# Four graph layers on one core: node stages in chunks, scans that begin at zero, backward messages summed in place

## The chip, the cores and the metric

The kernel runs on one core of a Trainium2 chip. The metric is the device time of one execution in microseconds (us). Engines by their names in the profile: PE is the matrix engine (PEld its weight loads), DVE the vector engine, ACT the scalar engine, POOL the GpSimd engine, SP the engine that here only issues DMAs. An engine works through its own instructions in order and waits for others through semaphores; DMAs run on 16 DMA engines beside them.

## The reference

12,500 nodes with 32 features, 200,000 edges (`src`, `dst`), the edges sorted by `dst`. Four layers stand one after the other, each reading `h = relu(layernorm(x))` and adding to `x`:

```python
h = norm(x); x = x + relu(concat(h, mean_by_dst(h[src])) @ W + b)                 # layer 0
h = norm(x); x = x + h + (softmax_by_dst(q[dst].k[src]) weighted sum of v[src]) @ Wo   # layer 1, 4 heads
h = norm(x); x = x + mlp_n(concat(sum_by_dst(mlp_f(h[dst], h[src], attr)),
                                  sum_by_src(mlp_b(h[src], h[dst], attr))))        # layer 2
h = norm(x); x = x + mean over 4 heads of (softmax_by_src(leaky(a_src + a_dst)) weighted sum of (h @ w)[dst]) + bias
```

So each layer has an edge part (fetch a row per edge, sum over the edges of a node) and a node part (take each node's sum, a small matrix product, add to x, normalise, prepare what the next edge part fetches).

## The kernel before

The edges lie as 128 partitions by 1,568 columns (`NC`), first sorted by destination, later by source too. Nodes lie as 128 partitions by 98 blocks (`NB`), padded to 104.

**Passes.** An edge pass goes over the columns in 28 pieces of 56 (`CW`, `PC`). POOL issues one indirect DMA per column that fetches 128 rows from a table in DRAM by the edges' other end (`got`, `l1got`, `comb`, `l3got`), 1,568 per pass. VectorE sums along each partition with scans: `state = mask * state + value`, one scan per feature (`sum_scans`, L672, and the loops at L996 and L1019), with the mask zero where a new node starts. A scan's first state is the last column of the piece before, handed over in a small tile (`tail`, `ncar`, `tailb`) as the scan's initial operand; in the first piece it is the constant 0.0. SP stores the running sums to DRAM by piece. Layer 2 has two passes' worth of indirect DMAs, since it also scatters its backward messages (`flow`).

**After each pass** a fix joins the sums that cross a partition (`SumFix`, `SoftFix`), then `put_ends` (L678) has POOL fetch each node's finished sum with 98 indirect DMAs, 128 nodes each. The node part is then a row of blocks, each over all 98 node blocks and each closed by a barrier of all engines: VectorE prepares the rows, `node_mm` (L708) multiplies (PE transposes, ACT copies, PE multiplies, VectorE adds into `Xs`; PE, ACT and VectorE work on different steps at once), `normalise` (L903) makes `Hs`, and another `node_mm` makes the tables of the next pass. Only then does POOL spread the next pass's row of each node over the edge array, again 98 indirect DMAs (L956, L1230), and begin the next pass. After layer 3 the result is stored from `Xs` in one DMA and a rest (L1498, L1499).

**Between layers 2 and 3** stands the backward sum: SP loads the scattered messages piece by piece (`came`, 56 columns of 34 floats, three buffers), VectorE sums them by source into a second tile (`total`, two buffers), and SP stores that to `back2` (L1349 to L1398). POOL meanwhile fetches the ends of the forward sums, then waits for the sums of the backward ones (`s_order1`).

**Order of the work.** It is written out by hand, one instruction stream per engine. A `Scope` that closes has POOL clear its semaphores (L71) behind a barrier, and POOL passes a drain at the end of each block.

Of the kernel before, what the change touches and what calls it, by code (L numbers as in the profile page):

```python
# [4 lines left out]
F32 = mybir.dt.float32  # L5
# [35 lines left out]
def gnn_kernel(nc, x, src, dst, edge_attr, W0, b0, Wq, Wk, Wv, Wo, W1f, b1f, W2f, b2f, W1b, b1b, W2b, b2b,  # L41
               W1n, b1n, W2n, b2n, w3, fc_w, fc_b, bias3, out):
    ctx = ExitStack()
    with ctx:
# [335 lines left out]
        b3r = sb("b3r", [1, 4, D], F32)  # L380
# [5 lines left out]
        def load_weights(act):  # L386
# [25 lines left out]
            load(b3r[0:1, :, :], bias3.unsqueeze(0).unsqueeze(1).to_broadcast([1, 4, D]))  # L412
# [295 lines left out]
        def node_mm(name, c, units, W, view, weights, bias, put, hidden=None):  # L708


            per = min(4, 512 // W)
            steps = -(-units // per)
            turned = [sb(f"{name}turned{u}", [P, per * P], F32, c) for u in range(2)]
            hid = [sb(f"{name}hid{u}", [P, per * P], F32, c) for u in range(2)] if hidden else turned
            s_tr, s_in, s_h, s_hr, s_mm, s_out = (sem(name + n) for n in ("tr", "in", "h", "hr", "mm", "out"))

            def size(s):
                return min(per, units - s * per)

            with nc.Block() as block:  # L720
                @block.tensor
                def _(pe):
                    for t in range(steps + 2):
                        if t < steps:
                            if t >= 2:
                                pe.wait_ge(s_in, t - 1)
                            for j in range(size(t)):
                                ins = pe.transpose(psum[t % 2][:, j * P:(j + 1) * P], view(t * per + j), ident[:, :])  # L728
                            ins.then_inc(s_tr, 1)
                        h = t - 1  # L730
                        if hidden and 0 <= h < steps:
                            pe.wait_ge(s_in, h + 1)
                            if h >= 2:
                                pe.wait_ge(s_hr, h - 1)
                            pe.matmul(psum[2 + h % 2][:, 0:size(h) * P], hidden[0][:, :], turned[h % 2][:, 0:size(h) * P], start=True, stop=True)\
                              .then_inc(s_h, 1)
                        o = t - 2
                        if 0 <= o < steps:
                            n = size(o)
                            pe.wait_ge(s_hr if hidden else s_in, o + 1)  # L740
                            if o >= 2:
                                pe.wait_ge(s_out, o - 1)
                            bank = psum[4 + o % 2]
                            if bias is not None:
                                pe.matmul(bank[:, 0:n * W], ones[0:1, :], bias[:, 0:n * W], start=True, stop=False, skip_group_check=True)  # L745
                            for j in range(n):
                                ins = pe.matmul(bank[:, j * W:(j + 1) * W], hid[o % 2][:, j * P:(j + 1) * P], weights, start=bias is None,  # L747
                                                stop=True, skip_group_check=True)
                            ins.then_inc(s_mm, 1)

                @block.scalar
                def _(act):
                    for t in range(steps + 1):
                        if t < steps:
                            if t >= 2:
                                act.wait_ge(s_h if hidden else s_mm, t - 1)
                            act.wait_ge(s_tr, t + 1)
                            act.activation(turned[t % 2][:, 0:size(t) * P], psum[t % 2][:, 0:size(t) * P], ACT.Copy).then_inc(s_in, 1)
                        h = t - 1
                        if hidden and 0 <= h < steps:  # L760
                            if h >= 2:
                                act.wait_ge(s_mm, h - 1)
                            act.wait_ge(s_h, h + 1)
                            act.activation(hid[h % 2][:, 0:size(h) * P], psum[2 + h % 2][:, 0:size(h) * P], ACT.Relu, bias=hidden[1][:, 0:1])\
                               .then_inc(s_hr, 1)

                @block.vector
                def _(dve):
                    for s in range(steps):
                        dve.wait_ge(s_mm, s + 1)  # L770
                        put(dve, s * per, size(s), psum[4 + s % 2][:, 0:size(s) * W]).then_inc(s_out, 1)
# [98 lines left out]
        with Scope() as c:  # L870
# [5 lines left out]
            with nc.Block() as block:  # L876
                @block.gpsimd
                def _(pool):
                    fix.pool(pool)
                    put_ends(pool, sums0, 0, lambda b: ends[:, b, :], s_ends0)  # L880
# [644 lines left out]
```

## Time and profile before

| | us |
|---|---|
| median of 3 runs (lowest, highest) | 14,025.32 (14,010.37, 14,027.51) |
| the profiled execution's own time | 14,021.11 |
| its span, first to last instruction | 14,019.3 |

How to read the rows. The page's first part gives an engine's busy time and its share of the span. The view of windows gives for one stretch (us from the span's start) its length, each engine's busy time with the number of its instructions, the granted clock of TensorE as a share of full speed, the mean busy share of the 16 DMA engines (it passes 1 where packets of one engine overlap) and GB/s. The view of waits names an engine and the line whose instruction waited, who released it, the total, the number of waits and the longest. Groups by line give line, engine, operation, tile written and tiles read, shapes, count, then busy time in all, mean ns of one, and the idle time of the engine before them. Neighbouring scans overlap in time, so what one costs is busy time over count, not its mean duration. The timeline gives start, duration, engine, line and operation. `q` behind an engine's name marks its sequencer.

### The profile page before, as it was taken

What the parts mean: (1) busy time and instruction counts of PE and PEld (TensorE: products, weight loads), DVE (VectorE), ACT (ScalarE), POOL (GpSimd) and SP (SyncE); (2) the same over time, 40 slices, a digit from 0 to 9 for tenths busy, and PEclk for the clock granted to TensorE, in tenths of its full rate; (3) what the DMA queues carried; (4) which work ended last, traced back from release to release, by engine and by line L of the source; (5) the groups of instructions that cost most, each with busy time, mean ns of one, the idle gap of its engine ahead of it and who ended that gap; (6) DMA issues with size and microseconds to landing.
All of it is one profiled execution on the core that took longest, in us unless ns stands there. A gap on an engine that the chain in (4) does not pass through costs nothing. (4 is left out here: it accounts for less than half of the span.)

```text
span 14019.3 us, 93708 instructions
## 1 busy us (share of the span) xinstructions
PE 5475.0 (39%) x26613; PEld 3895.1 (28%) x26940; DVE 5074.0 (36%) x16503; ACT 2297.9 (16%) x6585; POOL 9829.8 (70%) x10211
## 2 busy tenths in 40 slices
PE   8888885266663200000024655555455310000002
PEld 6776664144442100000012333333233200000002
DVE  7655453355553133333211010101010242655552
ACT  0433332144442000000011111111111000000000
POOL 0777777777777577777667777777777636777773
PEclk9555555677776555555555555555555555555555
DMA  0222221222221122222111111111111233222221
GB/s 12 60 58 50 53 50 46 82 56 56 58 56 36 31 55 55 55 55 55 31 34 33 27 33 27 33 27 33 27 33 24 73 103 32 68 71 72 72 72 49
DMA packets 902039, 685.58 MB, mean 49 GB/s; under 512 B 670168, under 2 KB 827992, under 8 KB 894360
## 3 DMA queue, kind: packets, MB, share of 16 engines
q1 hardware_dynamic: 571948, 487.82, 11.8%
q0 software_dynamic: 326560, 191.43, 8.3%
q8 instruction: 223, 3.65, 0.1%
q14 instruction: 288, 2.36, 0.1%
q10 hardware_dynamic: 3020, 0.32, 0.0%
HBM read 373.74 MB, written 305.14 MB: 48 GB/s over the span
## 5 line engine op out<-in xcount | busy, mean ns | idle before, releaser
L572 POOL DMA_INDIRECT rec<-slot,place x1568 | 1585.4, 1011 | 855.6 <-issue 460.2
L824 POOL DMA_INDIRECT got<-table,far x1568 | 1515.4, 966 | 494.8 <-issue 477.4
L965 POOL DMA_INDIRECT l1got<-table,far x1568 | 1496.4, 954 | 500.5 <-issue 500.5
L1247 POOL DMA_INDIRECT flow<-message,turn x1568 | 1503.7, 959 | 488.5 <-issue 477.6
L965 POOL DMA_INDIRECT l3got<-table,far x1568 | 1481.8, 945 | 499.8 <-issue 499.8
L1239 POOL DMA_INDIRECT comb<-table,far x1568 | 1481.7, 945 | 477.7 <-issue 477.7
L1055 PE MATMUL banks<-fix_diag,ones 128*128 128x512 f32 x4 | 4.1, 1141 | 4315.3 <-DVE fix_diag L1079 4315.3
L1055 PEld LDWEIGHTS banks<-fix_diag,ones 128*128 128x128 f32 x4 | 1.0, 311 | 4316.0 <-DVE fix_diag L1079 4316.0
L1318 PE MATMUL banks<-ident,comb 128*80 128x128 f32 x1568 | 393.1, 407 | 1917.4 <-DMA comb<-table,far 1917.4
L1272 DVE COPY message<-far 128x56 int32<-128x56 int32 x28 | 7.4, 263 | 3047.3 <-DMA flow<-message,turn 3047.3
L361 PE MATMUL banks<-rank0base,rank0Of 128*128 128x98 f32 x3136 | 1045.6, 440 | 0.0
L1318 PEld LDWEIGHTS banks<-ident,comb 128*80 128x80 f32 x1568 | 288.6, 202 | 1972.6 <-issue 1940.3
L361 PEld LDWEIGHTS banks<-rank0base,rank0Of 128*128 128x128 f32 x3136 | 818.6, 320 | 0.0
L1021 DVE TENSOR_TENSOR_SCAN l3out<-banks,tail,l3out 128x56 f32<-128x56 f32 x3564 | 804.9, 311 | 1.0
L361 PE MATMUL banks<-rank1base,rank1Of 128*128 128x98 f32 x3136 | 771.1, 335 | 0.0
L1333 PE MATMUL banks<-w,hid 128*128 128x64 f32 x3136 | 740.0, 414 | 0.0
L1333 PEld LDWEIGHTS banks<-w,hid 128*128 128x128 f32 x3136 | 668.1, 314 | 242.4 <-issue 242.4
L1324 PE MATMUL banks<-feat,wflow 80*128 80x512 f32 x784 | 722.7, 1023 | 0.0
L361 PEld LDWEIGHTS banks<-rank1base,rank1Of 128*128 128x128 f32 x3136 | 602.0, 238 | 0.0
L1289 ACT ACTIVATE feat<-banks 80x512 f32<-80x512 f32 x392 | 232.5, 593 | 2059.0 <-PE banks L1318 2057.5
L1123 DVE TENSOR_TENSOR l1near<-l1near,l1got 128x1792 f32<-128x1792 f32 x28 | 57.0, 2036 | 1287.0 <-DMA l1got<-table,far 1287.0
L358 PE MATMUL banks<-rank1B,rank1A 128*128 128x98 bf16 x1568 | 411.2, 262 | 188.0 <-ACT rank1base L320 160.8
(313 smaller groups left out, 13396.5 us busy)
## 6 DMA issues: line engine op xcount, KB each, us to landing
sums<-l3out SPq DMA_DIRECT2D x28, 3808.0 KB, 11.4
rank0row<-lows SPq DMA_DIRECT2D x56, 896.0 KB
rank1row<-lows SPq DMA_DIRECT2D x56, 896.0 KB
sums<-l1out SPq DMA_DIRECT2D x28, 1120.0 KB, 4.2
spread<-zeros SPq DMA_DIRECT2D x126, 224.0 KB
came<-flow SPq DMA_DIRECT2D x28, 952.0 KB, 6.7
rec<-slot,place POOLq DMA_INDIRECT x1568
got<-table,far POOLq DMA_INDIRECT x1568
```

The source lines that it names most:

```text
L358: pe.matmul(psum[0][:, 0:NB], A[:, :, j], B[:, :, j], start=False, stop=False, skip_group_check=True)\
L361: pe.matmul(R, self.Of[h % 2][:, j, :], self.base[n % 2][:, :], start=True, stop=False, skip_group_check=True)
L572: pool.indirect_dma_start(rec, bass.IndirectOffsetOnAxis(ap=place[u][:, j:j + 1], axis=0), slots[u][:, j, :], None).then_inc(s_put[u], 16)
L824: pool.indirect_dma_start(got[i % 3][:, j, :], None, table0, bass.IndirectOffsetOnAxis(ap=far[0][:, i * CW + j:i * CW + j + 1], axis=0))\
L965: pool.indirect_dma_start(self.gots[i % 2][:, j, :], None, self.table, bass.IndirectOffsetOnAxis(ap=far[self.k][:, i * CW + j:i * CW + j + ...
L1021: ins = dve.tensor_tensor_scan(out[:, :, f], self.fall[u][:, :, h], out[:, :, f], 0.0 if i == 0 else tail[:, f:f + 1], ALU.mult, ALU.add)
L1239: pool.indirect_dma_start(comb[i % 2][:, j, 0:D], None, table2, bass.IndirectOffsetOnAxis(ap=far[0][:, i * CW + j:i * CW + j + 1], axis=0))\
L1247: pool.indirect_dma_start(flow, bass.IndirectOffsetOnAxis(ap=turn[:, at:at + 1], axis=0), message[(i - 1) % 2][:, j, :], None).then_inc(s_ ...
L1289: act.activation(feat[t % 2][:, :], psum[t % 2][0:FW, :], ACT.Copy).then_inc(s_feat, 1)
L1318: ins = pe.transpose(psum[t % 2][0:FW, j * P:(j + 1) * P], comb[u][:, t % PG * GC + j, :], ident[:, :])
L1324: pe.matmul(psum[2 + h % 2][:, :], wflow[:, :], feat[h % 2][:, :], start=True, stop=True).then_inc(s_hidden, 1)
L1333: ins = pe.matmul(bank[:, j * 2 * D:(j + 1) * 2 * D], hid[o % 2][:, j * P:(j + 1) * P], w2[:, :], start=False, stop=True, skip_group_check ...
```

## The change

Four parts.

- **Node stages in chunks.** `node_mm` and `normalise` of the node parts go. A class `NodeStage` takes their place: 98 node blocks in 13 chunks of 8, in one block per stage. `put_ends_by_chunk` issues the same 98 fetches, each chunk with a semaphore of its own from a ring of four; VectorE waits for one chunk, prepares it (`feed`), PE transposes, ACT copies, PE multiplies, VectorE adds, then normalises the chunk before it, and PE, ACT and VectorE make its part of the next pass's tables (`second`). PSUM and the turned rows have one buffer, so a chunk's product waits until the chunk before is added. `put_spread_by_chunk` has POOL spread a chunk once it is ready, and SP stores the tables, at the end the result too, chunk by chunk.
- **The block ends after the spread.** A scope of its own holds the next pass, so a barrier and POOL's clearing of semaphores now stand between spread and pass; SP waits there for all spread rows to land.
- **Scans begin from zero.** Every scan of sums has 0.0 as initial operand. In pieces after the first, one instruction (in the passes of layers 1 and 3 up to three) adds carry times mask to the first column before the scans.
- **Backward sum in place.** 14 pieces of 112 columns in four buffers; the scans write over the messages they read, and SP stores from the same tile, 32 of every 34 floats. A load into a buffer waits until the store from it has landed. Some small work for layer 3 (`prod`, `col`, `w3a`, `exists`) moves ahead of the loop.

The diff, cut to its core:

```diff
-        def sum_scans(dve, to, of, mask, i, carry):
-
+        def sum_scans(dve, link, to, of, mask, i, carry):
+
+            if i:
+                link(dve.scalar_tensor_tensor(of[:, 0, 0:D], carry, mask[:, 0:1], of[:, 0, 0:D], ALU.mult, ALU.add))
             for f in range(D):
-                ins = dve.tensor_tensor_scan(to[:, :, f], mask, of[:, :, f], 0.0 if i == 0 else carry[:, f:f + 1], ALU.mult, ALU.add)
+                ins = dve.tensor_tensor_scan(to[:, :, f], mask, of[:, :, f], 0.0, ALU.mult, ALU.add)
             return ins
...
+        CB = 8
+        CHUNKS = -(-NB // CB)
...
+        def put_ends_by_chunk(pool, sums, k, to, steps):
+
+            for t, (landed, earlier_ones, these) in enumerate(steps):
+                if earlier_ones:
+                    pool.wait_ge(landed, earlier_ones)
+                for b in range(real(t).start, real(t).stop):
+                    pool.indirect_dma_start(to(b), None, sums, bass.IndirectOffsetOnAxis(ap=lasti[k][:, b:b + 1], axis=0))\
+                        .then_inc(landed, 16)
+
+        def put_spread_by_chunk(pool, to, k, rows, ready, done):
+
+            for t in range(CHUNKS):
+                pool.wait_ge(ready, t + 1)
+                for b in range(real(t).start, real(t).stop):
+                    pool.indirect_dma_start(to, bass.IndirectOffsetOnAxis(ap=firsti[k][:, b:b + 1], axis=0), rows[:, b, :], None)\
+                        .then_inc(done, 16)
...
+            def pe(self, pe):
+                for t in range(CHUNKS + 1):
+                    if t < CHUNKS:
+                        n = wide(t) // self.per
+                        pe.wait_ge(self.s_fed, t + 1)
+                        for j in range(n):
+                            unit = self.fed[t % 2][:, j * self.per:(j + 1) * self.per, :].rearrange("p r f -> p (r f)")
+                            ins = pe.transpose(psum[j // 4][:, j % 4 * P:(j % 4 + 1) * P], unit, ident[:, :])
+                        ins.then_inc(self.s_tr, 1)
+                        pe.wait_ge(self.s_turned, t + 1)
+                        if self.hidden:
+                            pe.matmul(psum[2][:, 0:n * P], self.hidden[0][:, :], self.turned[:, 0:n * P], start=True, stop=True)\
+                              .then_inc(self.s_hid, 1)
+                            pe.wait_ge(self.s_rect, t + 1)
+                        if t:
+                            pe.wait_ge(self.s_x, t)
...
+                        for j in range(n):
+                            ins = pe.matmul(psum[3][:, j * self.W:(j + 1) * self.W], self.hid[:, j * P:(j + 1) * P], self.weights,
+                                            start=self.bias is None, stop=True, skip_group_check=True)
+                        ins.then_inc(self.s_mm, 1)
...
+            def dve(self, dve, link, feed, add, put=None):
+
+                for t in range(CHUNKS + 2 if self.second else CHUNKS + 1 if self.norm else CHUNKS):
+                    if t < CHUNKS:
+                        dve.wait_ge(self.steps[t][0], self.steps[t][2])
+                        if t >= 2:
+                            dve.wait_ge(self.s_tr, t - 1)
+                        feed(dve, link, t, self.fed[t % 2]).then_inc(self.s_fed, 1)
...
+                    if t < CHUNKS:
+                        dve.wait_ge(self.s_mm, t + 1)
+                        add(dve, padded(t), psum[3][:, 0:wide(t) // self.per * self.W]).then_inc(self.s_x, 1)
+                    if normed:
+                        dve.wait_ge(self.s_dev, h + 1)
+                        link(dve.reciprocal(self.scale[:, 0:m], self.dev[:, 0:m]))
+                        link(dve.tensor_tensor(Hs[:, at, :], Hs[:, at, :], self.scale[:, 0:m].unsqueeze(2).to_broadcast([P, m, D]), ALU.mult))
+                        dve.tensor_scalar(Hs[:, at, :], Hs[:, at, :], 0.0, None, ALU.max).then_inc(self.s_norm, 1)
...
+                def _(sp):
+                    for t in range(CHUNKS):
+                        sp.wait_ge(node0.ready, t + 1)
+                        sp.dma_start(by_node(query)[:, real(t), :], qs[:, real(t), :]).then_inc(s_tables1, 16)
+                        sp.dma_start(by_node(table1)[:, real(t), :], kv[:, real(t), :]).then_inc(s_tables1, 16)
+                    sp.wait_ge(s_tables1, 32 * CHUNKS)
+                    sp.wait_ge(s_spread1, 16 * NB)
...
+                    put_ends_by_chunk(pool, sums0, 0, lambda b: ends[:, b, :], node0.steps)
+                    put_spread_by_chunk(pool, spread, 0, qs, node0.ready, s_spread1)
...
-                    for i in range(PC + 2):
-                        if i < PC:
-                            if i >= 3:
-                                sp.wait_ge(s_scanb, i - 2)
-                            sp.dma_start(came[i % 3][:, :, :], by_edge(flow, i)).then_inc(s_came[i % 3], 16)
+                    for i in range(BC + 2):
+                        if i < BC:
+                            if i >= BR:
+                                sp.wait_ge(s_keptb[i % BR], kept_back(i - BR))
+                            sp.dma_start(came[i % BR][:, :, :], stretch(flow, i)).then_inc(s_came[i % BR], 16)
                         if i >= 2:
                             sp.wait_ge(s_sumsb, i - 1)
-                            sp.dma_start(by_edge(back2, i - 2), total[i % 2][:, :, :]).then_inc(s_keptb[i % 2], 16)
+                            sp.dma_start(stretch(back2, i - 2), came[(i - 2) % BR][:, :, 0:D]).then_inc(s_keptb[(i - 2) % BR], 16)
...
+                    for i in range(BC):
+                        dve.wait_ge(s_came[i % BR], (i // BR + 1) * 16)
...
-                            dve.wait_ge(s_keptb[i % 2], i // 2 * 16)
-                        mask = psum[2][:, 0:CW]
-                        link(dve.tensor_copy(mask, keep[1][:, piece(i)]))
-                        sum_scans(dve, total[i % 2], came[i % 3], mask, i, tailb).then_inc(s_scanb, 1)
+                        mask = psum[2][:, 0:BW]
+                        link(dve.tensor_copy(mask, keep[1][:, at]))
+                        sum_scans(dve, link, rows, rows, mask, i, tailb[:, :]).then_inc(s_scanb, 1)
                         dve.wait_ge(s_scanb, i + 1)
-                        link(dve.tensor_copy(tailb[:, :], total[i % 2][:, CW - 1, :]))
+                        link(dve.tensor_copy(tailb[:, :], rows[:, BW - 1, 0:D]))
...
+                    if i:
+                        start = self.fall[u][:, 0, :]
+                        dve.tensor_tensor(tail[:, 0:W].rearrange("p (h f) -> p h f", h=HEADS), tail[:, 0:W].rearrange("p (h f) -> p h f", h=HEADS),
+                                          start.unsqueeze(2).to_broadcast([P, HEADS, FW]), ALU.mult)
+                        link(dve.tensor_tensor(tail[:, W:W + HEADS], tail[:, W:W + HEADS], start, ALU.mult))
+                        link(dve.tensor_tensor(out[:, 0, 0:W + HEADS], out[:, 0, 0:W + HEADS], tail[:, 0:W + HEADS], ALU.add))
                     for f in range(W + HEADS):
                         h = f // FW if f < W else f - W
-                        ins = dve.tensor_tensor_scan(out[:, :, f], self.fall[u][:, :, h], out[:, :, f], 0.0 if i == 0 else tail[:, f:f + 1],
-                                                     ALU.mult, ALU.add)
+                        ins = dve.tensor_tensor_scan(out[:, :, f], self.fall[u][:, :, h], out[:, :, f], 0.0, ALU.mult, ALU.add)
```

How it moves instructions. On POOL, between the fetch of layer 0's sums (`ends`) and the first fetch of layer 1's pass (`l1got`), in the kernel before:

```order
L697 DMA sums<-fix_row,fixi 200832x32
L681 DMA ends<-sums,lasti 128x32 x98
L876 UNCONDITIONAL_BRANCH
L68 UNCONDITIONAL_BRANCH
L71 ISA x9
L67 UNCONDITIONAL_BRANCH
L1133 UNCONDITIONAL_BRANCH
L956 DMA spread<-qs,firsti 200832x32 x98
L959 DMA qfirst<-query,near 128x32
L965 DMA l1got<-table,far 128x64 x1568
```

and in the changed one:

```order
L699 DMA sums<-fix_row,fixi 200832x32
L744 DMA ends<-sums,lasti 128x32 x98
L752 DMA spread<-qs,firsti 200832x32 x98
L1181 UNCONDITIONAL_BRANCH
L68 UNCONDITIONAL_BRANCH
L71 ISA x18
L67 UNCONDITIONAL_BRANCH
L1230 UNCONDITIONAL_BRANCH
L1016 DMA qfirst<-query,near 128x32
L1022 DMA l1got<-table,far 128x64 x1568
```

The spread stands right behind the ends, and the block's end with its clears (L71) stands behind the spread instead of ahead of it.

On SP, the first loads and stores of the backward sum, before:

```order
L1355 DMA came0<-flow 128x1904
L1355 DMA came1<-flow 128x1904
L1355 DMA came2<-flow 128x1904
L1358 DMA back2<-total0 128x1792
L1355 DMA came0<-flow 128x1904
L1358 DMA back2<-total1 128x1792
L1355 DMA came1<-flow 128x1904
L1358 DMA back2<-total0 128x1792
L1355 DMA came2<-flow 128x1904
```

and changed, where one load has 112 columns and the store's shape is 112 rows of 32 floats per partition instead of 1,792 floats in one run:

```order
L1492 DMA came0<-flow 128x3808
L1492 DMA came1<-flow 128x3808
L1492 DMA came2<-flow 128x3808
L1495 DMA back2<-came0 128x112x32
L1492 DMA came3<-flow 128x3808
L1495 DMA back2<-came1 128x112x32
L1492 DMA came0<-flow 128x3808
L1495 DMA back2<-came2 128x112x32
L1492 DMA came1<-flow 128x3808
```

On VectorE, the end of a piece in layer 3's pass (scans are listed under the name of their operand form), before:

```order
L1011 TENSOR_TENSOR l3arg<-l3out 128x220
L1012 TENSOR_TENSOR l3arg<-l3arg,banks 128x224
L1014 COPY peak<-l3out 128x4
L1446 TENSOR_TENSOR l3out<-l3got,banks 128x56x128
L1021 SCALAR_TENSOR_TENSOR l3out<-banks,tail,l3out 128x56 x132
L1024 COPY tail<-l3out 128x132
```

and changed, with the three instructions ahead of the 132 scans that no longer read `tail`:

```order
L1070 TENSOR_TENSOR l3arg<-l3arg,banks 128x224
L1072 COPY peak<-l3out 128x4
L1569 TENSOR_TENSOR l3out<-l3got,banks 128x56x128
L1079 TENSOR_TENSOR tail<-tail,banks 128x128
L1081 TENSOR_TENSOR tail<-tail,banks 128x4
L1082 TENSOR_TENSOR l3out<-l3out,tail 128x132
L1085 SCALAR_TENSOR_TENSOR l3out<-banks,l3out 128x56 x132
L1087 COPY tail<-l3out 128x132
```

The value is weighed as before (`l3out<-l3got,banks`), then come the three, then the scans.

## Rows read from the trace of the kernel before

**Rows 1.** Page, part 1: busy time of each engine over the span.
```profile
PE 5475.0 (39%) x26613; PEld 3895.1 (28%) x26940; DVE 5074.0 (36%) x16503; ACT 2297.9 (16%) x6585; POOL 9829.8 (70%) x10211
```

**Rows 2.** Windows: two stretches between passes; columns as the first line names.
```profile
core 0: us, PE busy (x) PEld busy (x) DVE busy (x) ACT busy (x) POOL busy (x), PEclk, DMA share, GB/s
4468.40:4831.60 363.20, 75.23 (x261) 50.56 (x260) 49.80 (x83) 16.59 (x41) 190.96 (x199) 0.53 0.13 22
11114.80:11727.80 613.00, 54.80 (x296) 38.54 (x296) 278.00 (x1105) 22.33 (x35) 286.85 (x299) 0.54 0.43 96
```

**Rows 3.** Waits of POOL: who it waited for, us, times, longest.
```profile
POOL spread L956 <- PEq L1128: 109.1, 1, 109.1
POOL spread L956 <- PEq L1447: 92.1, 1, 92.1
POOL spread L1230 <- POOLq L906: 44.3, 1, 44.3
POOL fix_b_row L695 <- DVEq L1400: 120.9, 1, 120.9
```

**Rows 4.** Groups by line of POOL: the node stages' gathers and spreads.
```profile
L681 POOL DMA_INDIRECT ends<-sums,lasti x294 | 277.6, 944 | 93.1 <-issue 88.6 <-DMA sums<-fix_row,fixi 4.5
L956 POOL DMA_INDIRECT spread<-qs,firsti x98 | 93.9, 959 | 138.7 <-PEq L1128 109.1 <-issue 29.6
```

**Rows 5.** Timeline of POOL at a boundary, its drain, the last end fetched.
```profile
11113.76 0.96 POOL L1247 DMA_INDIRECT flow<-message,turn  x1 [0.31 <-issue]
11128.06 0.98 POOL L695 DMA_INDIRECT fix_f_row<-sums,fixi  x1 [13.34 <-ACTq L1348]
...
L1206 POOLq DRAIN  x1: 9194/9194/9194, 11116.1 to 11116.1; - x1
...
13900.52 0.94 POOL L681 DMA_INDIRECT ends<-sums,lasti  x1 [0.30 <-issue]
```

**Rows 6.** Groups of VectorE by shape: scans with and without a carry tile.
```profile
L1021 DVE TENSOR_TENSOR_SCAN l3out<-banks,tail,l3out 128x56 f32<-128x56 f32 x3564 | 804.9, 311 | 1.0
L1021 DVE TENSOR_TENSOR_SCAN l3out<-banks,l3out 128x56 f32<-128x56 f32 x132 | 21.8, 246 | 0.0
L675 DVE TENSOR_TENSOR_SCAN total<-banks,tailb,came 128x56 f32<-128x56 f32 x864 | 197.4, 311 | 1.0
L675 DVE TENSOR_TENSOR_SCAN total<-banks,came 128x56 f32<-128x56 f32 x32 | 5.4, 244 | 0.0
```

**Rows 7.** Windows: backward sum; output store; three message loads; 144-byte rows stored.
```profile
11134.00:11380.30 246.30, 1.66 (x7) 1.57 (x8) 237.49 (x1054) 0.00 (x0) 93.53 (x99) 0.50 0.61 213
14007.60:14016.50 8.90, 0.00 (x0) 0.00 (x0) 0.00 (x0) 0.00 (x0) 0.00 (x0) 0.50 1.57 180
11128.30:11136.40 8.10, 0.00 (x0) 0.00 (x0) 2.15 (x12) 0.00 (x0) 1.72 (x2) 0.50 0.95 365
11630.70:11660.00 29.30, 0.00 (x0) 0.00 (x0) 0.00 (x0) 0.00 (x0) 22.29 (x24) 0.50 1.52 62
```

**Rows 8.** Chain of waits at the end, one step; then lines there.
```profile
13924.11 1.84 PE banks L747 x8
13925.96 0.91 PE banks L728 x4
13926.86 0.72 PE banks L745 x2
...
L758 ACT ACTIVATE n3bturned<-banks 128x512 f32<-128x512 f32 x24 | 14.3, 598 | 212.6 <-PE banks L728 149.3 <-PE banks L747 63.3
L1492 DVE TENSOR_TENSOR ends<-ends,den 128x12544 f32<-128x12544 f32 x1 | 13.2, 13224 | 0.0
```

**Rows 9.** Groups by line of POOL: indirect DMAs beside and without bf16 VectorE work.
```profile
L572 POOL DMA_INDIRECT rec<-slot,place x1568 | 1585.4, 1011 | 855.6 <-issue 460.2 <-DMA slot<-in_edge_attr_dram 378.0 <-DVE place L302 17.4
L965 POOL DMA_INDIRECT l3got<-table,far x1568 | 1481.8, 945 | 499.8 <-issue 499.8
```

More of the change, by code:

```diff
@@ L706, in dve @@
                 dve.tensor_tensor(self.row[:, :], self.row[:, :], bank[:, 0:D], ALU.add).then_inc(self.ready, 1)
[L708 to L771, printed above, removed]
@@ new lines, in gnn_kernel, with real, wide, padded @@
+        CB = 8
+        CHUNKS = -(-NB // CB)
+        def real(t):
+            return slice(t * CB, min((t + 1) * CB, NB))
+        def wide(t):
+            return min(CB, NB - t * CB + 2)
+        def padded(t):
+            return slice(t * CB, t * CB + wide(t))
+        class Ends:
+            def __init__(self):
+                self.ring, self.total = [pool_sem(f"ends_ring{u}") for u in range(4)], [0] * 4
+            def plan(self):
+                steps = []
+                for t in range(CHUNKS):
+                    u, n = t % 4, real(t).stop - real(t).start
+                    steps.append((self.ring[u], self.total[u], self.total[u] + 16 * n))
+                    self.total[u] += 16 * n
+                return steps
@@ L904, in normalise, with __init__ @@
-        def normalise(name, c):
-            norm = Norm(name, c)
-            with nc.Block() as block:
-                @block.vector
-                def _(dve):
-                    link = chained(dve, "chain_" + name)
-                    norm.dve_first(dve, link)
-                    norm.dve_second(dve, link)
-                @block.scalar
-                def _(act):
-                    norm.act(act)
         class SoftPass:
-            def __init__(self, name, c, k, NW, GW, FW, table, spread_d, sums, first, rows, first_rows, stores):
+            def __init__(self, name, c, k, NW, GW, FW, table, spread_d, sums, first, first_rows, s_spread):
@@ L921, in __init__ @@
                 self.k, self.NW, self.GW, self.FW, self.W = k, NW, GW, FW, HEADS * FW
-                self.table, self.spread_d, self.sums, self.rows, self.first_rows, self.stores = table, spread_d, sums, rows, first_rows, stores
+                self.table, self.spread_d, self.sums, self.first_rows, self.s_spread = table, spread_d, sums, first_rows, s_spread
                 ring = lambda n, shape: [sb(f"{name}{n}{u}", shape, F32, c) for u in range(2)]
@@ L954, in pool @@
             def pool(self, pool):
-                for b in range(NB):
-                    pool.indirect_dma_start(self.spread_d, bass.IndirectOffsetOnAxis(ap=firsti[self.k][:, b:b + 1], axis=0),
-                                            self.rows(b), None).then_inc(self.s_spread, 16)
-                pool.wait_ge(self.s_table, 16 * len(self.stores))
                 pool.indirect_dma_start(self.first[:, :], None, self.first_rows,
@@ L1154, in _ @@
                     fix.pool(pool)
-                    put_ends(pool, sums1, 0, lambda b: ends[:, b, :], s_ends1)
+                    put_ends_by_chunk(pool, sums1, 0, lambda b: ends[:, b, :], node1.steps)
+                    put_spread_by_chunk(pool, spread, 0, Hs, node1.ready, s_spread2)
                 @block.tensor
@@ new lines, in _ @@
+                    for a in range(2):
+                        link(dve.tensor_tensor(prod[:, :, :], w3r[:, :, :], fcr[:, a:a + 1, :].to_broadcast([P, HEADS, D]), ALU.mult))
+                        link(dve.tensor_reduce(col[:, a, :], prod[:, :, :], X, ALU.add))
+                    for r in range(4):
+                        rows = slice(r * D, (r + 1) * D)
+                        dve.tensor_copy(w3a[rows, r * 2 * HEADS:(r + 1) * 2 * HEADS], col[rows, :, :].rearrange("p a h -> p (a h)"))
+                    link(dve.memset(keep[1][:, 0:1], 0.0))
```

386 lines of the change are left out of this document (241 added, 145 removed).

## Prediction

> **What bounds the kernel now.** I read the busy shares first, then POOL's waits, then windows around the places where POOL waits. POOL is busy for 70% of the span, and no other engine for more than 39% [rows 1]. Its indirect DMAs are issued back to back: 98 ends are 0.944 us each and 88.6 us of issue over three groups of 98, so 0.944 + 0.30 = 1.25 us from one to the next, and 122.3 us for 98 [rows 4]. While POOL issues, the other engines have time to spare; the end moves only where POOL stands still, or after its last DMA. The long waits are four: 109.1 us between layers 0 and 1, 44.3 between 1 and 2, 92.1 between 2 and 3, each in front of the spread, and 120.9 us in front of the join of the backward sums [rows 3]. The first window shows that: in 363 us between two passes POOL works 191, VectorE 50, ACT 17; the second, from the last flow to the spread of layer 3 and the backward sum in it, has 287 of 613 [rows 2]. The fifth place is the end. POOL's last end is fetched at 13,900.52 + 0.94 = 13,901.5 us [rows 5], and the span closes at 14,019.3: 117.8 us in which the last node part and the store run by themselves.
>
> The sum is made against the profiled execution: its own time 14,021.1, its span 14,019.3, 4.2 below the median of the runs, 14,025.3.
>
> **Three node stages.** The waits in front of the spreads go if a chunk's node work is ready by the time POOL comes back for it. POOL fetches a chunk of 8 in 8 x 1.25 = 10 us, needs 122.3 us for all ends, and then another 123.5 us for the spread (0.959 + 29.6/98, times 98) [rows 4]; the last chunk is spread last. So with a period P per chunk the last is ready about 12.4 + 14 P after the first end is issued (a fetch and a landing, 13 chunks, one round for normalising), and has until 122.3 + 12 x 9.98 - 5 = 237: P may be 16. What P is: the whole wait of 109.1 us held a product, a normalisation and a second product for all 13 chunks, 8.4 us each [rows 3], with engines side by side. If nothing overlapped, PE 75.2, VectorE 49.8 and ACT 16.6 us of the window make 141.6 / 13 = 10.9 us [rows 2], and some 4 us of hand-offs between engines are my estimate on top: 15. Either is under 16, so I take the three waits as gone.
>
> What is late next is the block's end, which was ahead of the spread, inside the wait, and is now between spread and pass, with twice the clears. Where such an end lies between two DMAs of POOL, the trace has 13.34 us from the last flow to the first fix, of which POOL's drain is 9.2 [rows 5]; a landing of 4.5 / 3 = 1.5 us [rows 4] is in it. I take 12 per boundary (bounds 9 and 16). Queued behind it are the pass's first fetches on POOL, and all of the pass waits for them. SP's wait for the spread's landing ends inside POOL's drain. The tables' stores, 13 per table, start earlier than before; of the 29.3 us in which the 144-byte rows were stored [rows 7] a thirteenth, 2.3 us, is left behind the last chunk, beside the drain. (109.1 - 12) + (44.3 - 12) + (92.1 - 12) = **-209.5 us**.
>
> **Backward sum.** Before, VectorE set it: busy 237.5 of 246.3 us while the DMA engines were at 0.61 [rows 7]. 28 pieces of scans are 202.8 us [rows 6], the rest 34.7 / 28 = 1.2 per piece. No row has a scan of 112 columns. It can't be under that of 56, 0.169, and hardly over twice that, 0.338; I take 0.28, nearer to twice. With 1.9 us of small work per piece VectorE needs 14 x (32 x 0.28 + 1.9) = 152 us (178 by the upper end). But the store now reads rows of 128 bytes out of 136, 14,336 of them per piece, where it read one run per partition. The nearest row is the store of the result, also 128-byte rows: 180 GB/s; loads in long runs make 365 [rows 7]. A store of 1.835 MB is then 10.2 us, a load of 1.95 MB 5.3. They share the 16 engines, so from the first store, near 11,148, 14 x 10.2 + 11 x 5.3 = 201 us follow: 11,349, with a landing and some 9 us for the 98 gathers beside them 11,360, where it was 11,380: **-20 us**. So the bound moves from VectorE to DMA, and the price per row decides. Its ends: rows cost nothing extra, VectorE-bound, -77; or as the 144-byte rows at 62 GB/s [rows 7], 144 / 62 x 16 = 37 ns per row and engine, 33 us per store, about +320.
>
> The one row on short rows shows half the rate of long runs. The Trainium skill (DMA: Bandwidth & Descriptors, Why small descriptors are slow) states a fixed overhead of about 3 cycles per packet and 32 bytes of metadata per descriptor. For 128 bytes in 32-byte beats that is 4 / 7 of full rate, by it 208 GB/s, an estimate, and the store would be 14 x 1.4 = 19 us cheaper in all; trace and rule agree that short rows cost, and differ by 15% in how much.
>
> **Scans from zero.** With a carry tile a scan is 804.9 / 3564 = 0.226 us, without 21.8 / 132 = 0.165: 61 ns less [rows 6]. POOL sets the passes' pace, so this counts only in the last piece of a pass, behind POOL's last fetch. There it is 132 x 0.061 = 8.0 us in layer 3, less some 0.9 for the three added instructions (an estimate: three small ones at 0.3), so 7.1; 1.4 and 1.7 by the same working for the 36 and 32 scans of layers 1 and 0: **-10.2 us**. Elsewhere it is hidden behind POOL; were that cover gone, it would still be a gain.
>
> **The end.** The last ends are fetched from 13,901.5 - 122.3 = 13,779.2; the first chunk is there 10 + 1.5 later, 13,790.7. One buffer of PSUM and of turned rows, and VectorE's order (feed, then wait for the product), make a chunk's steps a chain: PE 1.84 + 0.91 + 0.72 = 3.47 per 4 units, twice, 6.9; ACT 2 x 0.598 = 1.2; the product with the weights of 8 of 98 blocks 13.2 x 8 / 98 = 1.1 [rows 8]; with three small instructions ahead of it, the add and hand-offs (1.8, an estimate) **11 us**, over POOL's 10. Twelve chunks and a last of half width end at 13,790.7 + 12 x 11 + 5.5 = 13,928.2. The result's store was 8.9 us [rows 7]; its last thirteenth with its landing is 2.4, the close 14,019.3 - 14,016.5 = 2.8: 13,933.4, **-85.9 us**. If the chain takes 9 or 13 us, it is 20 to 25 off.
>
> Sum: -209.5 - 20 - 10.2 - 85.9 = -325.6; 14,021.1 - 325.6 + 4.2 = 13,699.7, **13,700 us**.
>
> **Rivals.**
> - B, short rows cost nothing in the store, since the DRAM side is one run. VectorE bounds the backward sum, -77 instead of -20: 13,640. Against it: 180 GB/s.
> - C, POOL's DMAs get slower where VectorE now works beside them. For it: the DMAs of the first stage, beside VectorE, take 1,011 ns against 945 [rows 9]. 66 ns x 7 groups of 98 = 45 us: 13,745. Against it: those 945 are themselves beside VectorE's scans. The Trainium skill (SBUF — State Buffer, SBUF: two separate sides) has VectorE and GpSimd share a port pair under an exclusive lock, which keeps GpSimd from writing descriptors while VectorE is in a 2-port mode; the 1,011 agree in sign, the 945 show that not all VectorE work does it.
> - D, a short row costs 20 ns per engine, between the 11.4 ns that 180 GB/s makes (128 / 180 x 16) and 37. Stores of 18 us, 14 x 18 + 59 = 311 from 11,148: 11,469 with the rest, +88 where I have -20: 13,800.
> - E, they cost the 37 ns: the backward sum +320, which eats all else, 14,040, no change.
> - F, the slower side: chunks do not keep up. Each goes through PE, ACT and VectorE and back with one buffer, and every hand-off is in the chain. Over P = 16 the three stages pay 14 us per us of P, the end 12.5 from 11 on. All gains are gone at P = 21 (3 x 70 + 125 = 335); at 24 it is 3 x 112 + 162 = 498: 14,200, slower. Against it: 15 is already the sum with nothing side by side.
>
> **Numbers.** My case 0.60, B 0.12, C 0.12, D 0.10, E 0.03, F 0.03. The range 13,620 to 13,800 holds my case with its bounds (boundaries -9 to +12, the chain of the end about 25 either way), B and C, and half of D. A measurement of this kernel tells 0.2%, 28 us, from no change: faster 0.94 (my case and B to D), same 0.03 (E), slower 0.03 (F).
>
> **What would show it.** Right: POOL's waits in front of the spreads under 1 us; a gap of 10 to 15 between the last spread and the first fetch of the next pass; in the backward sum a DMA share near 1 and VectorE below 0.8 busy, with SP's stores near 10 us; scans of the passes at 0.165 us; the span's close about 32 us behind POOL's last end. Wrong: waits of 10 us or more inside a spread (F), gathers near 1 us in the node stages (C), VectorE over 0.95 busy in the backward sum (B), or a backward sum that ends after 11,400 on the old clock (D, E).

## The result, and the profile after

The changed kernel takes 13,697.28 us in the median of 4 runs (13,695.44 to 13,712.40), the kernel before 14,024.65: a ratio of 0.9771, 95% interval 0.9754 to 0.9788. The forecast was 13,700. The profiled execution has a span of 13,693.9 us where it was 14,019.3: 325.4 less.

Page of the changed kernel, part 1 (columns as in [rows 1]):

```profile
PE 5626.4 (41%) x26901; PEld 3939.9 (29%) x26901; DVE 4633.8 (34%) x16778; ACT 2301.3 (17%) x6620; POOL 9825.9 (72%) x10211
```

POOL has the same 10,211 instructions and the same busy time; only its idle time went. VectorE lost 440 us of work, more than the whole gain, and that is not where the gain is from.

Waits of POOL in the changed kernel, the lines that answer to [rows 3]:

```profile
POOL spread L752 <- issue: 89.7, 294, 0.3
POOL fix_b_row L697 <- DMA back<-came: 107.9, 1, 107.9
POOL fix_row L697 <- POOLq L67: 14.5, 1, 14.5
POOL afirst L1016 <- PEq L1570: 12.4, 1, 12.4
POOL qfirst L1016 <- PEq L1225: 11.6, 1, 11.6
POOL hfirst L1339 <- POOLq L67: 11.5, 1, 11.5
```

All 294 spreads wait 0.3 us, for nothing but issue: the three long waits in front of them are gone. In their place are 11.6, 11.5 and 12.4 us in front of the first fetch of the next pass. The wait for the backward sums is still there, 107.9 us where it was 120.9, and its releaser is now a DMA, the store, where it was VectorE.

Groups by line, the answers to [rows 4] and [rows 6]:

```profile
L744 POOL DMA_INDIRECT ends<-sums,lasti x294 | 278.7, 948 | 93.1 <-issue 88.7 <-DMA sums<-fix_row,fixi 4.4
L752 POOL DMA_INDIRECT spread<-qs,firsti x98 | 93.9, 958 | 29.9 <-issue 29.9
...
L1085 DVE TENSOR_TENSOR_SCAN l3out<-banks,l3out 128x56 f32<-128x56 f32 x3696 | 611.4, 252 | 1.0
L677 DVE TENSOR_TENSOR_SCAN came<-banks,came 128x112 f32<-128x112 f32 x448 | 127.5, 367 | 0.5
```

POOL's fetches and spreads take what they took (948 and 958 ns, were 944 and 959), though VectorE now works beside them. A scan of 56 columns from zero is 611.4 / 3696 = 0.165 us, one of 112 columns 127.5 / 448 = 0.285.

Windows of the backward sum: all its scans; one store; one load.

```profile
11006.00:11214.00 208.00, 0.00 (x0) 0.00 (x0) 145.97 (x525) 0.00 (x0) 92.61 (x98) 0.50 1.19 227
11052.50:11064.00 11.50, 0.00 (x0) 0.00 (x0) 10.08 (x37) 0.00 (x0) 8.76 (x10) 0.50 1.30 176
11063.00:11069.50 6.50, 0.00 (x0) 0.00 (x0) 1.53 (x6) 0.00 (x0) 4.75 (x6) 0.50 0.99 322
```

VectorE is busy for 146 of 208 us, the DMA engines at 1.19, where they had 237 of 246 and 0.61 [rows 7]: the bound has moved from the one to the other. A store takes 11.5 us.

Timelines of the end: POOL's last end, then VectorE, where two chunks of the last stage follow each other.

```profile
13668.89 0.94 POOL L744 DMA_INDIRECT ends<-sums,lasti  x1 [0.30 <-issue]
...
13652.67 0.42 DVE L880 TENSOR_TENSOR Xs<-Xs,banks 128x256 f32<-128x256 f32 x1 [8.00 <-PE banks L799]
13653.00 0.17 DVE L1598 TENSOR_SCALAR den<-ends 128x32 f32<-128x32 f32 x1
13653.84 1.22 DVE L1601 TENSOR_TENSOR n_fed<-ends,banks 128x1024 f32<-128x1024 f32 x1
13663.06 0.42 DVE L880 TENSOR_TENSOR Xs<-Xs,banks 128x256 f32<-128x256 f32 x1 [8.01 <-PE banks L799]
```

From one add to the next it is 13,663.06 - 13,652.67 = 10.4 us, of which VectorE stands 8.0 waiting for PE. The span closes at 13,693.9, 24 us behind the last end, where it was 117.8 [rows 5].

### The profile page after: what moved, and what is told of

It reads as the page before. It is cut to its first block and busy times, and to the rows that moved or that the text cites. A ratio compares the mean times of both kernels' runs of the same rounds, so it can differ in the third digit from the quotient of the medians.

```text
span 13693.9 us, 94084 instructions
## 1 busy us (share of the span) xinstructions
PE 5626.4 (41%) x26901; PEld 3939.9 (29%) x26901; DVE 4633.8 (34%) x16778; ACT 2301.3 (17%) x6620; POOL 9825.9 (72%) x10211
## 5 line engine op out<-in xcount | busy, mean ns | idle before, releaser
L342 PE MATMUL banks<-earlier,identb 128*128 128x512 bf16 x784 | 425.4, 543 | 722.3 <-DVE rank1O L298 557.0
L1085 DVE TENSOR_TENSOR_SCAN l3out<-banks,l3out 128x56 f32<-128x56 f32 x3696 | 611.4, 252 | 1.0
## 6 DMA issues: line engine op xcount, KB each, us to landing
sums<-l3out SPq DMA_DIRECT2D x28, 3808.0 KB, 11.4
```

The costliest lines, as they stand in the source:

```text
L342: pe.matmul(bank[:, :], identb[:, :], earlier[:, :, :].rearrange("p c e -> p (c e)"), start=True, stop=False, skip_group_check=True)
L1085: ins = dve.tensor_tensor_scan(out[:, :, f], self.fall[u][:, :, h], out[:, :, f], 0.0, ALU.mult, ALU.add)
```

## Experiments

Each kernel is the changed one with the edit shown. Kernels were run in three groups, each on one chip beside the kernel before, whose medians there were 14,033.0 (e1 to e4), 14,032.5 (e5 to e8) and 14,027.3 (e9, e10); so ratios are compared across groups, and waits rather than times. `...` in an edit stands for lines left out; A, B and C are the theories of the run's own expectation, not the prediction's rivals.

**e1_own_tile**: the scans write to a tile of their own, and the messages have two buffers instead of four.

```diff
-            BW, BR = 2 * CW, 4
+            BW, BR = 2 * CW, 2
...
-sp.dma_start(stretch(back2, i - 2), came[(i - 2) % BR][:, :, 0:D])
+sp.dma_start(stretch(back2, i - 2), total[i % 2][:, :, :])
...
-sum_scans(dve, link, rows, rows, mask, i, tailb[:, :])
+sum_scans(dve, link, total[i % 2], rows, mask, i, tailb[:, :])
```

> The changed kernel with one difference: the scans of the backward sum write to tiles of their own (total, two buffers of 112 columns), so each store reads one run of 14,336 bytes per partition instead of 112 rows of 128 bytes; the message tiles have two buffers, which is all that fits. Theory A, the short rows of the store set the backward sum: VectorE sets it instead, 14 pieces of 10.9 us = 152, and POOL's wait in front of the backward join falls from 107.9 to about 35 us, the time from 13,697 to about 13,625 (-70). Rival B, the hand-over of message buffers (a load that waits for the store from the same buffer) sets it: with two buffers in place of four it gets no better, within 10 us of 13,697 or above. Rival C, the bytes moved set it: no change.

Measured: 13,635.49, ratio 0.9717 (0.9703 to 0.9730). The wait, and the window over the backward sum:

```profile
POOL fix_b_row L697 <- DVEq L1558: 43.1, 1, 43.1
...
11022.00:11189.00 167.00, 2.07 (x8) 1.85 (x8) 152.43 (x541) 0.00 (x0) 92.83 (x99) 0.50 0.86 304
```

As A has it: VectorE is busy for 152 of 167 us and the releaser again. The wait is 8 us above the 35 expected.

**e2_whole_rows**: in place, but with whole rows.

```diff
-back2 = dram("back2", [ER + P, D], F32)
+back2 = dram("back2", [ER + P, MW], F32)
...
-sp.dma_start(stretch(back2, i - 2), came[(i - 2) % BR][:, :, 0:D])
+sp.dma_start(stretch(back2, i - 2), came[(i - 2) % BR][:, :, :])
```

> The changed kernel with one difference: back2 has rows of 34 floats, and the store in place writes whole rows of the message tile, one run of 15,232 bytes per partition; four buffers and the load's wait for the store stay as they are. The 98 gathers and the join of backward ends fetch rows of 136 bytes. Theory A (short rows): as with a tile of its own, the wait in front of the backward join falls to 35 to 40 us, time about 13,625. Rival B (the wait of a load for the store of its buffer): the period of 17 us per piece stays, no change. Rival C (bytes): 6% more bytes stored, no change or a few us more.

Measured: 13,636.34, ratio 0.9715 (0.9702 to 0.9728).

```profile
POOL fix_b_row L697 <- DMA back<-came: 31.4, 1, 31.4
...
11018.00:11175.40 157.40, 2.07 (x8) 1.85 (x8) 151.75 (x542) 0.00 (x0) 92.81 (x98) 0.50 0.87 332
```

More bytes, the same buffers and the same wait of a load for a store, and 76.5 us less wait: B and C fall. VectorE is busy for 152 of 157 us. The medians of e1 and e2 fell by 62 and 61 us against the changed kernel's result, not by the 64.8 and 76.5 of the waits: both profiles have another wait, of 11.5 and 11.7 us, that the changed kernel's has not (last section).

**e3_half_rows**: the same bytes in twice as many rows.

```diff
-sp.dma_start(stretch(back2, i - 2), came[(i - 2) % BR][:, :, 0:D])
+for half in (slice(0, D // 2), slice(D // 2, D)):
+    sp.dma_start(stretch(back2, i - 2)[:, :, half], came[(i - 2) % BR][:, :, half])
```

> The changed kernel with one difference: each store of the backward sum is made as two, of 16 floats per row each, so the same bytes go in twice as many rows of 64 bytes. Theory A, a short row has a price of its own (about 12.5 ns on one of the 16 engines, whatever its bytes): a store takes 22.4 us instead of 11.2, a piece 28 instead of 17, the backward sum 157 us more, time about 13,850. Rival C, the price is by the byte: no change, 13,697.

Measured: 13,843.96 (one run). The wait, and SP's queue (start, duration):

```profile
POOL fix_b_row L697 <- DMA back<-came: 237.8, 1, 237.8
...
11134.62 15.66 SPq L1496 DMA_DIRECT2D back<-came  x2
11150.33 10.64 SPq L1492 DMA_DIRECT2D came<-flow  x1
11161.01 15.06 SPq L1496 DMA_DIRECT2D back<-came  x2
```

A piece takes 11,161.0 - 11,134.6 = 26.4 us where it took 17, the wait is 130 longer (157 expected). Taking off the 5.5 us that a load had of the 17, a store goes from 11.5 to 20.9: 1.8 times for twice the rows and the same bytes. So most of the price is the row's; that each store is also two DMAs here, and what that costs, no run separates. By the Trainium skill (DMA: Bandwidth & Descriptors, Why small descriptors are slow) a row of 64 bytes would be 2 beats and about 3 cycles, 5 against 7 for 128 bytes, so 1.4 times, an estimate; the measurement, 1.8, decides: here the fixed part is larger than that, unless the second DMA made it so.

**e4_alone**: no overlap of POOL with the stages.

```diff
-    pool.wait_ge(ready, t + 1)
+    pool.wait_ge(ready, CHUNKS)
...
+    if t == 0:
+        for s, _, total in self.steps[-4:]:
+            dve.wait_ge(s, total)
...
-        dve.wait_ge(self.steps[t][0], self.steps[t][2])
```

> The changed kernel with the overlap of POOL and the node stages taken out: VectorE waits for all 98 ends before the first chunk, and POOL waits for the last chunk before the spread. So POOL's wait in front of each spread, and the time behind the last end, are what 13 chunks take by themselves. Theory A, a chunk is a chain of hand-overs of about 10 us in itself (10.4 in the last stage, 11.2 between layers 2 and 3, read from the changed kernel's trace): waits of about 140 us between layers 0 and 1, 80 between 1 and 2, 150 between 2 and 3, 136 at the end instead of 24; in all +480, about 14,175, slower than the unchunked kernel before; the whole gain of the node stages is then overlap. Rival B, the 10 us in the changed kernel are POOL's pace and a chunk by itself takes no longer than a thirteenth of the block-wise stage (8.4 us): waits of 109, 44 and 92 and some 110 at the end: +330, about 14,025.

Measured: 14,158.35 (one run). POOL's waits, its last end and the span:

```profile
POOL spread L752 <- DVE t L1486: 148.7, 1, 148.7
POOL spread L752 <- DVE kv L1182: 124.7, 1, 124.7
POOL spread L752 <- DVE Hs L874: 67.4, 1, 67.4
...
14019.33 0.95 POOL L744 DMA_INDIRECT ends<-sums,lasti  x1 [0.30 <-issue]
...
span 14156.6 us, 93718 instructions
```

124.7, 67.4, 148.7, and 136.3 behind the last end. Each is more than the block-wise stage took (109.1, 44.3, 92.1 [rows 3] and 117.8), 114 us in all. In chunks the node work is slower; the gain is the overlap alone. A holds, with its first two waits 15 and 13 us too long.

**e5_spread_last**: chunks of ends along with the stage, the spread behind all of it.

```diff
-    pool.wait_ge(ready, t + 1)
+    pool.wait_ge(ready, CHUNKS)
```

> The changed kernel with half of the overlap: the node stage runs along with the fetch of the ends, but POOL waits for the last chunk before the first spread. With the chunks alone measured at 124.7, 67.4 and 148.7 us (9.6, 5.2 and 11.4 per chunk), theory A, either overlap hides what fits under POOL's 10 us per chunk: waits of 15 to 20 us between layers 0 and 1, some 10 between 1 and 2, 30 to 40 between 2 and 3, +60 in all, about 13,760. Rival B, only the overlap with the spread hides the stage, since chunks that land one by one are no earlier than all of them: waits as with the stage alone, 125, 67 and 149, about 14,035.

Measured: 13,780.67 (one run).

```profile
POOL spread L752 <- DVE t L1484: 37.3, 1, 37.3
POOL spread L752 <- DVE kv L1180: 24.5, 1, 24.5
POOL spread L752 <- DVE Hs L872: 10.8, 1, 10.8
```

72.6 us of waits instead of 340.8: the overlap with the fetch of the ends hides four fifths by itself, and the overlap with the spread, in the changed kernel, the rest. B falls. What the overlap with the spread would hide alone no run shows.

**e6_carry**: the scans take the carry again.

```diff
-            if i:
-                link(dve.scalar_tensor_tensor(of[:, 0, 0:D], carry, mask[:, 0:1], of[:, 0, 0:D], ALU.mult, ALU.add))
...
-ins = dve.tensor_tensor_scan(to[:, :, f], mask, of[:, :, f], 0.0, ALU.mult, ALU.add)
+ins = dve.tensor_tensor_scan(to[:, :, f], mask, of[:, :, f], 0.0 if i == 0 else carry[:, f:f + 1], ALU.mult, ALU.add)
...
```

> The changed kernel with the scans as they were: the carry is the initial operand, and the added instructions for the first column are gone. VectorE gets some 440 us more work (61 ns for each of about 7,300 scans). Theory A, POOL covers all of it but the last piece of three passes: POOL's gap behind the passes of layers 0, 1 and 3 grows from 14.5, 24.5 and 48.7 to about 16.1, 26.6 and 56, in all +11, about 13,708. Rival B, the scans hold the passes up elsewhere too (a buffer that VectorE gives back later): 50 us or more.

Measured: 13,721.08, ratio 0.9779 (0.9765 to 0.9792), against 0.9768 (0.9755 to 0.9781) of the changed kernel in e10: the intervals overlap. The gaps say more:

```profile
POOL fix_row L1100 <- POOLq L67: 81.9, 2, 56.0
POOL fix_row L695 <- POOLq L67: 16.1, 1, 16.1
```

Without the edit they are 73.2 (2) and 14.5: the three gaps grow by 10.3 us, to within 0.8 us of those before the change. VectorE's busy time is 5,070 us again, 436 more than in the changed kernel; the rest of that is covered, as A has it. The median is 24 us above e10's: beside the gaps, this profile has a wait of 11.6 us that e10's has not (last section).

**e7_chunks_of_4**: `CB = 4` instead of 8.

> The changed kernel with chunks of 4 node blocks instead of 8 (25 chunks, 5 us of POOL each). Theory A, the 10.4 us of a chunk in the last stage are in good part hand-overs that don't shrink: some 7 us per chunk of 4, over POOL's 5, so the time from the last end to the close grows from 24 to 60 to 80 us, and the time to about 13,745; the three stages ahead of spreads still have 10 us per chunk of 4 and show no wait. Rival B, a chunk's time goes with its blocks: the close comes some 5 us sooner, 13,692.

Measured: 13,718.74 (one run).

```profile
13673.45 0.94 POOL L744 DMA_INDIRECT ends<-sums,lasti  x1 [0.30 <-issue]
...
span 13716.9 us, 94729 instructions
```

42.5 us behind the last end instead of 24, and no wait in a spread. A's direction and less than its size: from add to add a chunk of 4 takes 6.1 to 6.2 us, not 7, where one of 8 takes 10.4.

**e8_one_block**: in layers 1 and 2 stage and pass share one block.

```diff
...
                     put_spread_by_chunk(pool, spread, 0, qs, node0.ready, s_spread1)
+                    pool.wait_ge(s_tables1, 32 * CHUNKS)
...
-        with Scope() as c:
             qfirst = sb("qfirst", [P, D], F32, c)
...
                     put_spread_by_chunk(pool, spread, 0, Hs, node1.ready, s_spread2)
+                    pool.wait_ge(s_table2, 16 * CHUNKS)
...
-        with Scope() as c:
...
```

> The changed kernel with the block's end taken out from between spread and pass in layers 1 and 2: stage and pass stand in one block, and POOL waits only for the landing of the table's stores before its first fetch (between layers 2 and 3 the tiles of both don't fit, so it stays). Theory A, the 11.6 and 11.5 us there are the block's end and nothing else holds the pass: gaps of 0.3 to 2 us, -20, about 13,677. Rival B, the landing of the spread or of the tables is late too, and the pass begins no sooner: within 5 us of 13,697.

Measured: 13,694.49 (13,681.79 to 13,697.07), ratio 0.9758 (0.9744 to 0.9771), against 0.9768 (e10): the times alone are unclear.

```profile
POOL qfirst L1046 <- issue: 0.3, 1, 0.3
POOL hfirst L1376 <- issue: 0.3, 1, 0.3
POOL flow L1390 <- ACT message L1447: 22.4, 2, 11.6
```

Both gaps are gone, 22.5 us; 2.7 come back in later gaps. In the profiled execution POOL then stood 11.6 us in front of the first scatter of layer 2, which the changed kernel's profile doesn't have; the other wait in that row, 10.8 us for the last messages, it has too. The last section has more on it.

**e9_both**: e2 and e8 together.

> The changed kernel with whole rows stored in the backward sum and with stage and pass in one block in layers 1 and 2, both at once. They lie at different places of POOL's line, so theory A has them add: 76 us (the wait in front of the backward join was 31.4 with whole rows, 107.9 without) and 22 us (two gaps of 11.5 that were 0.3 in one block): 98 below the changed kernel, about 13,605. Rival B, the earlier passes give some of it back at a later wait: 30 us or more above that.

Measured: 13,598.44, ratio 0.9699 (0.9686 to 0.9712); the changed kernel in the same group 13,697.14. By the medians it is 98.7 us less, 98 expected.

```profile
POOL fix_b_row L697 <- DMA back<-came: 31.9, 1, 31.9
```

In the profiles the two add: e10's wait there is 108.3, so 76.4 us, and the same 22.5 less 2.7 as in e8, 96.2 in all. That the medians come so close to 98 is partly luck: the runs here spread over 22 us, and the profiled one, 13,588.47, is 106 us below e10's, because a wait of 10.7 us in the last piece of layer 2 is gone too, which neither edit touches (last section).

**e10_changed**: the changed kernel itself, no edit.

> The changed kernel itself, on the chip of the other kernel of this call, as its base line. The trace of its first profile has the first piece of layer 2's messages at a granted clock of 0.95 and no wait of POOL for it; other kernels had it at 0.50 and a wait of 11.6 us there. Theory A, the clock of that piece goes one way or the other from one execution to the next, whatever the kernel: times in two groups some 11 us apart, 13,695 and 13,707. Rival B, it goes with the kernel's program: all runs near 13,697.

Measured: 13,694.61, 13,698.05, 13,693.96, 13,706.61 and 13,697.14, ratio 0.9768 (0.9755 to 0.9781). With the four runs of the result, seven of nine lie at 13,694 to 13,699 and two at 13,707 and 13,712, some 10 and 16 us above the others. That there are two such runs fits A, that most are in one group fits B: unclear.

## Why the prediction was right, and where its sizes were off

- **Node stages**, -209.5 forecast: (109.14 - 11.62) + (44.34 - 11.53) + (92.07 - 12.38) = -210.0. The boundary of 12 was right to half a microsecond, and e8 shows for the first two that it is the block's end: with the block gone, so is the gap. A chunk by itself takes 124.7 / 13 = 9.6, 5.2 and 11.4 us (e4), under my bound of 15 and of 16. The last is over POOL's 10, and still no spread waits, because a chunk has the fetch of the others and their spread to get ready (e5).
- **Backward sum**, -20 forecast: from the last flow to the join of the backward ends it was 265.6 us and is 256.5, -9. The mechanism was right, DMA takes over from VectorE because of 128-byte rows (e1, e2, e3), and a row's price was mis-sized: a store takes 11.5 us where I took 10.2, and with its load a piece is 17.0 us where 15.5 was in the sum. The gathers beside it are not the reason: they were in the sum once, as 9 us. The last of them is issued at 11,131, and from 11,148 on, with none beside it, a piece is still 16.1 us from store to store. The three SP issues, then a window over the last stores:

```profile
11148.14 0.43 SPq L1495 DMA_DIRECT2D back<-came  x1
11164.12 0.44 SPq L1495 DMA_DIRECT2D back<-came  x1
11180.25 0.44 SPq L1495 DMA_DIRECT2D back<-came  x1
...
11214.00:11238.00 24.00, 2.08 (x8) 1.85 (x8) 5.87 (x18) 0.00 (x0) 0.00 (x0) 0.50 0.90 148
```

So the gathers make 0.9 of the 1.5 us, some 6 us for the seven pieces beside them. The rest is the price of the short rows with their load, 0.6 per piece; and the last stores, with neither gathers nor loads beside them, go at 148 GB/s, 12.4 us each, where the result's store went at 180 [rows 7]. By an estimate from these numbers, 11 pieces at 0.6 and two stores at 2.2 are 11 us, about the size of the miss. What was mis-sized is thus the price carried over from the result's store; why the same row length is dearer here stays open. The 0.28 us of a 112-column scan were 0.285. What the row's form costs, e2 gives: 76 us of wait. Wider pieces without short rows are worth 120.9 - 43.1 = 78 (e1, scans from zero included); storing in place from a tile with rows of 34 gives 65 of that away.

- **Scans from zero**, -10.2 forecast: the gaps behind the passes went from 16.1, 26.6 and 56.1 to 14.5, 24.5 and 48.7, -11.0; undone, +10.3 (e6). 436 us of VectorE's work bought 11.
- **The end**, -85.9 forecast: 117.8 to 24.0, -93.8. The chain per chunk was sized at 11 and is 10.4, 12.5 times 0.6 = 7.5: the hand-overs, my estimate, were too dear. That the 10.4 are the chain and not POOL's pace, e4 shows: with all ends there from the start, it is 14,073.85 - 14,063.46 = 10.4 us from add to add as well.
- The four are -323.9 of the span's -325.4. The two sizes that were off, 11 too good and 8 too bad, cancelled; the closeness of the sum is partly that.
- **Rivals.** B's bound of VectorE is what e1 and e2 have, not the changed kernel. C: the gathers take 948 and 944 ns beside the node work, so POOL pays about 1 us here in all. D and E: 11.5 us for 14,336 rows are 12.8 ns per row and engine, and the last stores' 12.4 us are 13.8, not 20 or 37. (E's +320 is about +300 by the sum's own terms: 14 x 33 + 59 + 11 from 11,148 is 11,680, where it was 11,380.) F: the period is at most 11.4.

## What to carry to other kernels

Where one engine issues all the fetches, look for its idle time and not for the others' busy time: cutting the work of a covered engine by 436 us gave 11, and making work slower but side by side gave 300. A store in place from a tile with a gap in its rows trades long runs for short ones; count rows before bytes. And when an edit makes the engine that bounded a loop faster, work out the next bound, DMA here, from the nearest row, and give that row a range: a store of 128-byte rows went at 180 GB/s in one place of this program and at 148 in another.

## What was not expected of the hardware

**TensorE's clock in one piece.** The profiles fall in two kinds at the first piece of layer 2's messages. Windows over the same 44 us, the changed kernel, then e2:

```profile
7104.40:7148.40 44.00, 43.85 (x224) 27.52 (x224) 0.00 (x0) 23.74 (x55) 33.33 (x36) 0.95 0.26 25
```

```profile
7104.50:7148.50 44.00, 44.00 (x127) 26.76 (x128) 0.00 (x0) 13.96 (x32) 33.33 (x36) 0.50 0.10 14
```

At a granted clock of 0.95 PE makes 224 matmuls in 44 us, at 0.50 (the lower level, 1.2 GHz) 127, and the piece takes 79 us instead of 44. POOL then waits 11.6 us for the messages. In all twelve profiles the two go together: 0.93 to 0.95 and no wait for this piece (before, changed, e7, e9, e10), 0.50 and a wait of 11.5 to 11.7 (e1 to e6, e8). PE had stood idle for over 83 us ahead of it in the changed kernel and in e2 alike. What decides the level no run shows. The last piece of the same messages, again 224 matmuls with PE idle for 62 us ahead of them, has both levels too. The changed kernel, then e9:

```profile
10833.80:10877.80 44.00, 44.00 (x125) 25.89 (x123) 0.00 (x0) 14.55 (x32) 33.51 (x35) 0.50 0.06 14
```

```profile
10811.00:10855.00 44.00, 44.00 (x221) 27.55 (x218) 0.00 (x0) 23.57 (x54) 33.45 (x35) 0.93 0.07 15
```

In eleven profiles it is at 0.50 and POOL waits 10.7 to 10.9 us for it; in e9 alone it is at 0.93 and there is no wait. So an execution can lose two steps of some 11 us each. The first is the size of e8's missing gain: its profiled run (13,693.32) has both waits, and one of its five runs is 11.5 us below it. e9's profiled run has neither wait and is the fastest of its five, the slowest of which is 22 us above it. That fits a level that changes from one execution of a kernel to the next. It is not shown: the one kernel with two profiles, the changed one, has the same levels in both.

**A DMA issue that holds its queue.** Behind a store of 14,336 short rows SP's next load stands in the queue for 15 us before SP goes on; behind a store of long runs (e2) for 0.43. The changed kernel, then e2:

```profile
11047.76 15.36 SPq L1492 DMA_DIRECT2D came<-flow  x1
11063.17 0.43 SPq L1495 DMA_DIRECT2D back<-came  x1
11064.44 15.63 SPq L1492 DMA_DIRECT2D came<-flow  x1
11080.11 0.44 SPq L1495 DMA_DIRECT2D back<-came  x1
```

```profile
11049.27 0.32 SPq L1495 DMA_DIRECT2D back<-came  x1
11049.63 0.43 SPq L1492 DMA_DIRECT2D came<-flow  x1
```

From store to store it is 16.9 us. In the code a load waits only for the store of four pieces before; by this trace it is the queue that made loads and stores follow one another, as the sum had them. Whether loads from a second queue would end sooner no run shows.
